# A written-out schedule for the last group's later layers, instead of the common schedule of the main loop

**Profile.** How to read it: one execution, slowest core, us unless ns; L and a number is a source line. 1 busy time by engine, 2 the same in 40 slices (tenths; PEclk the granted TensorE clock), 3 DMA queues, 4 the chain that set the end, 5 groups by cost and what they waited for, 6 DMA issues and landing times.

```text
span 1446.1 us, 26994 instructions
## 1 busy us (share of the span) xinstructions
PE 1361.2 (94%) x10607; PEld 1193.6 (83%) x10607; DVE 757.0 (52%) x2296; ACT 758.7 (52%) x2073; POOL 73.8 (5%) x114
## 2 busy tenths in 40 slices
PE   7799999999999999999999999999999999999666
PEld 7688879888888889888898889888898889887545
DVE  6544555446555465446555465455555455544523
ACT  3275667465465645465464655465463654564111
POOL 2000000010001000010000000010000100010000
PEclk9899999999999999999999999999999999999767
DMA  8211522132122311232112311213121121211000
GB/s 294 91 62 74 132 103 74 45 103 88 46 73 74 117 60 45 74 103 88 45 60 87 94 67 45 88 62 115 45 74 58 61 88 59 74 59 45 15 0 15
DMA packets 51436, 108.49 MB, mean 75 GB/s; under 512 B 8208, under 2 KB 31984, under 8 KB 50672
## 3 DMA queue, kind: packets, MB, share of 16 engines
q1 hardware_dynamic: 51312, 106.77, 22.3%
HBM read 89.98 MB, written 16.78 MB: 74 GB/s over the span
## 4 chain that ended last, share of the span: by engine, by line
PE 83%; DVE 10%; ACT 5%; issue 1%; DMA 0%; SPq 0%; DVEq 0%
PE bank L113 56%; PE bank L942 7%; PE bank L952 5%; PE bank L917 3%; PE bank L1045 3%; PE bank L931 2%; PE bank L1057 2%; ACT xn L708 1%; DVE least L1340 1%; DVE logit L1338 1%; PE bank L1005 1%; PE bank L907 1%; PE bank L1082 1%; DVE pt L1324 1%; ACT expo L683 1%
## 5 line engine op out<-in xcount | busy, mean ns | idle before, releaser
L1329 DVE SCALAR_TENSOR_TENSOR ao_lo<-bank,vecs,ao_hi 128x512 fp32r<-128x512 f32 x128 | 96.0, 750 | 195.4 <-ACT ao_hi L677 194.2
L113 PE MATMUL bank<-sv,ct_hi 128*128 128x256 f32 x1024 | 197.2, 291 | 0.0
L113 PE MATMUL bank<-so,ao_hi 128*128 128x256 f32 x1024 | 192.2, 286 | 0.0
L677 ACT ACTIVATE ao_hi<-bank,vecs 128x512 fp32r<-128x512 f32 x128 | 87.8, 686 | 180.1 <-PE bank L942 180.0
L683 ACT ACTIVATE expo<-logit,least 128x64 f32<-128x64 f32 x512 | 171.3, 337 | 19.2 <-DVE least L1340 19.2
L113 PEld LDWEIGHTS bank<-so,ao_hi 128*128 128x128 f32 x1024 | 163.4, 189 | 11.0 <-issue 3.4
L113 PEld LDWEIGHTS bank<-sv,ct_hi 128*128 128x128 f32 x1024 | 157.2, 190 | 0.5 <-issue 0.5
L702 ACT ACTIVATE q_sb<-bank,qbias,qscale 128x512 f32<-128x512 f32 x128 | 99.5, 778 | 97.5 <-PE bank L113 97.1
L113 PE MATMUL bank<-so,ao_lo 128*128 128x256 f32 x512 | 143.4, 280 | 0.0
L113 PE MATMUL bank<-sv,ct_lo 128*128 128x256 f32 x512 | 143.2, 280 | 0.0
L1338 DVE TENSOR_TENSOR logit<-bank,rr 128x256 f32<-128x256 f32 x128 | 54.2, 424 | 158.4 <-PE bank L952 158.3
(11 more groups left out here) (216 smaller groups left out, 2801.6 us busy)
## 6 DMA issues: line engine op xcount, KB each, us to landing
sv<-v_scratch SPq DMA_DIRECT2D x56, 512.0 KB, 3.4
so<-o_scratch SPq DMA_DIRECT2D x56, 512.0 KB, 3.2
xin<-in_x_dram SPq DMA_DIRECT2D x8, 512.0 KB, 5.3
cin<-in_ctx_dram SPq DMA_DIRECT2D x32, 128.0 KB, 4.8
xres<-in_x_dram SPq DMA_DIRECT2D x8, 512.0 KB, 4.3
c_scratch<-cs SPq DMA_DIRECT2D x8, 512.0 KB, 5.0
v_scratch<-sv SPq DMA_DIRECT2D x8, 512.0 KB, 2.9
o_scratch<-so SPq DMA_DIRECT2D x8, 512.0 KB, 2.6
```

Of the source, the lines that this page charges most:

```text
L113: last = pe.matmul(out, lhs[a], rhs[b], start=start and n == 0, stop=stop and n == 2, **kw)
L677: act.activation(ao_hi[:, :], pv_ps[:, :], ACT.Identity, bias=vecs[:, 4 * H + h % H:4 * H + h % H + 1]).then_inc(ao_hi_ready.sem, 1)
L1329: dve.scalar_tensor_tensor(out=ao_lo[:, :], in0=pv_ps[:, :], scalar=vecs[:, v:v + 1], in1=ao_hi[:, :].bitcast(F32), op0=ALU.add, op1=ALU.s ...
```

**Starting point.**

| what | value |
|---|---|
| time, median of 3 | 1443.72 us (1442.48 to 1445.31) |
| the profiled execution's own time | 1447.98 us |
| its span | 1446.1 us |
| TensorE matmul busy | 1361.2 us (94%) |
| VectorE busy | 757.0 us (52%) |
| ScalarE busy | 758.7 us (52%) |
| chain that ended last, by engine | PE 83%, DVE 10%, ACT 5%, issue 1% |

**Computes.**

```python
def reference(x, ctx_2048, g_xattn, g_ffn, ...):
    x = x + jnp.tanh(g_xattn[0]) * _L0_xattn_ref(_layernorm(x), ctx_2048, ...)   # x1
    x = x + jnp.tanh(g_ffn[0]) * _L0_ffn_ref(_layernorm(x), ...)                 # x2
    x = x + jnp.tanh(g_xattn[1]) * _L1_xattn_ref(_layernorm(x), ctx_2048, ctx_2048)  # x3
    x = x + jnp.tanh(g_ffn[1]) * _L1_ffn_ref(_layernorm(x), ...)                 # y
    return x

# _L0_ffn_ref: base plus the two best of eight low-rank experts
    base = x_flat @ W.T + b
    topk_logits, topk_idx = jax.lax.top_k(x_flat @ gate_w.T + gate_b, 2)
    gates = jax.nn.softmax(topk_logits, axis=-1)
    delta_all = jnp.einsum('ner,eor->neo', jnp.einsum('nd,erd->ner', x_flat, lora_A), lora_B)
# _L1_xattn_ref
    score = jax.nn.sigmoid(jnp.einsum('bdn,bdm->bnm', Q, K) / sqrt(dk))
    out = jnp.einsum('bvn,bnm->bvm', V, score)
# _L1_ffn_ref: the best of eight experts
    gate = jnp.argmax(prob, axis=-1)
    h = jnp.einsum('nd,erd->ner', xf, A) * mask[:, :, None]
    y = jnp.einsum('ner,eor->no', h, Bw) * SCALING * prob_sel
```

**Patch.** The last group (LAST, 7) and the one before it (NEXT, 6) get places of their own. In body 7 the later layers of group 6 run up to a head sooner, and the choice of its experts (third normalisation, turned tokens, gate logits) stands in body 7 and the first steps of body 8 instead of body 8. After four steps of body 8 every engine leaves the loop for a function `end()`, which writes out its order: group 7's layers, with group 6's expert products between them, and with idle products (`awake`: a product of weights already there, whose result is not used) where TensorE waits. In `end()` the banks of the attention are used too, each with the read that it must wait for. A normalisation is divided: VectorE does tiles 0 and 1, ScalarE 2 and 3. The mixture's dense part is made before its low-rank part. The last group's tokens are kept in another tile (xin), and its output is stored in two halves.

```diff
...
+    LAST, NEXT = NG - 1, NG - 2
+    newest[0], newest[1] = (x1_ready, LAST, 0), (x1_ready, LAST, 1)
+    newest[2], newest[3] = (pj_read, LAST, 3 * H - 2), (pj_read, LAST, 3 * H - 1)
+    newest[4], newest[5] = (l_ready, LAST, H - 1), (ao_ready, LAST, H - 1)
+    END = [(NEXT, CHOICE[0:2], (6, 7)), (NEXT, CHOICE[2:4], (6, 7)),
+           (NEXT, [("h", t, "T", hm_ready) for t in range(NT)], (2, 3, 4, 5)),
+           (LAST, MIXTURE, (6, 7, 0, 1)),
+           (NEXT, [("hm", t, "T", hmt_ready) for t in range(NT)], (2, 3, 4, 5)),
+           (LAST, [("lora", j, "S", x2_ready) for j in range(2)], (6, 7)), (LAST, [("xg", 0, "S", xgt_ready)], (0,)),
+           (LAST, CONTEXT, (1, 0, 6, 7, 2, 3, 4, 5, 1, 0)), (NEXT, [("y", j, "T", y_ready) for j in range(2)], (6, 7)),
+           (LAST, CHOICE, (2, 3, 4, 5)), (LAST, [("h", t, "T", hm_ready) for t in range(NT)], (1, 0, 6, 7)),
+           (LAST, [("hm", t, "T", hmt_ready) for t in range(NT)], (2, 3, 4, 5)),
+           (LAST, [("y", j, "T", y_ready) for j in range(2)], (1, 0))]
+    for g, uses, where in END:
+        for (name, i, _, read), bank in zip(uses, where):
+            HOME[name, i, g] = banks[bank], newest[bank]
+            newest[bank] = (read, g, i)
...
+    def tokens(g):
+
+        return xin if g == LAST else x2
+
+    def chosen(g, t):
+
+        return v_sb[:, t // 2, 2 * (t % 2):2 * (t % 2) + 2, :].rearrange("p a n -> p (a n)") if g >= NEXT else hm[:, t % 2, :]
+
+    def turned_rows(g, t):
+        if g >= NEXT:
+            return [v["q"][:, 0, t * C1:(t + 1) * C1].rearrange("p (k n) -> p k n", k=CT1) for v in (w_hi, w_lo)]
+        return [v[:, t % 2, :, :] for v in hmt]
...
-    AFF_AT = {(12, "b"): 0, (12, "d"): 1, (13, "b"): 2, (13, "d"): 3}
+    CHOICE_AT = {"xn3": (0, "a"), ("xt3", 0): (1, "b"), ("xt3", 1): (1, "c"), ("lg", 0): (1, "e"), ("lg", 1): (2, "b"),
+                 "choice": (2, "b"), "ex1": (2, "c"), "scale": (2, "d")}
+    AT = {"x2 moments": (10, "a"), "x2 variances": (10, "e"), "x2 scales": (11, "a"), "xn2": (11, "e"),
+          ("aff", 0): (12, "b"), ("aff", 1): (12, "d"), ("aff", 2): (13, "b"), ("aff", 3): (13, "d"),
+          ("att", 0): (14, "b"), ("att", 1): (14, "d"),
+          "x3 moments": (14, "e"), "x3 variances": (15, "a"), "x3 scales": (15, "c")}
+    LAST_AT = {"x2 moments": (10, "a"), "x2 variances": (10, "b"), "x2 scales": (10, "c"), "xn2": (10, "d"),
+               ("aff", 0): (11, "b"), ("aff", 1): (11, "d"), ("aff", 2): (12, "b"), ("aff", 3): (12, "d"),
+               ("att", 0): (13, "b"), ("att", 1): (13, "d"),
+               "x3 moments": (13, "e"), "x3 variances": (14, "a"), "x3 scales": (14, "b")}
+    LAST_CHOICE_AT = {"xn3": (14, "c"), ("xt3", 0): (15, "b"), ("xt3", 1): (15, "d"), ("lg", 0): (15, "e"),
+                      ("lg", 1): (H, "c"), "choice": (H + 1, "e"), "ex1": (H + 1, "e"), "scale": (H + 2, "e")}
+
+    def choices_of(b):
+
+        regular = [(b - 2, CHOICE_AT)] if "T" in parts_of(b) else []
+        return regular + ([(NEXT, LAST_CHOICE_AT)] if b >= LAST else [])
...
     def _(pe):
...
+        def mixture_base(dst, t):
+            for c in range(DC):
+                three(pe, dst[:, t % 2 * D:(t % 2 + 1) * D], [v[:, c, t * P:(t + 1) * P] for v in x2t],
+                      [v[:, c, :] for v in w0t], start=c == 0 and t % 2 == 0, stop=False, skip_group_check=True)
+
+        def mixture_lora(dst, t):
+            return three(pe, dst[:, t % 2 * D:(t % 2 + 1) * D], [v[:, t * P:(t + 1) * P] for v in xgt],
+                         [v[:, :] for v in b0t], start=False, stop=True, skip_group_check=True)
...
+        def awake(bank, n):
+
+            for _ in range(n):
+                pe.matmul(bank[:, :], w0t[0][:, 0, 0:P], w0t[0][:, :, :].rearrange("p c d -> p (c d)"),
+                          start=True, stop=True)
+
+        def end():
+            for t in range(NT):
+                expert_rows(NEXT, t)
+            pe.wait_ge(scales[0].sem, scales[0].count(LAST, 0))
+            awake(take("xt1", 0, LAST), 3)
+            pe.wait_ge(xn_half[0], 1)
+            turned(LAST, "xt1", 0, xn, xt1_full)
+            pe.wait_ge(xn1_ready.sem, xn1_ready.count(LAST, 0))
+            turned(LAST, "xt1", 1, xn, xt1_full)
+            awake(take("xa", 0, LAST), 4)
+            for j in range(2):
+                mixture_rows(LAST, j)
+            for t in range(NT):
+                expert_turned(NEXT, t)
+            dst = [take("lora", j, LAST) for j in range(2)]
+            for t in range(NT):
+                mixture_base(dst[t // 2], t)
+            gated_rows(LAST)
+            awake(take("aff", 0, LAST), 5)
+            pe.wait_ge(xgt_ready.sem, xgt_ready.count(LAST, 0))
+            for t in range(NT):
+                last = mixture_lora(dst[t // 2], t)
+                if t % 2:
+                    last.then_inc(lora_full.sem, 1)
+            awake(take("aff", 0, LAST), 4)
+            pe.wait_ge(x2_ready.sem, x2_ready.count(LAST, 1))
+            awake(take("aff", 0, LAST), 14)
+            pe.wait_ge(scales[1].sem, scales[1].count(LAST, 0))
+            awake(take("aff", 0, LAST), 3)
+            for t in range(NT):
+                affinity(LAST, t)
+            for j in range(2):
+                second_attention(LAST, j)
+            for j in range(2):
+                expert_out(NEXT, j)
+            pe.wait_ge(scales[2].sem, scales[2].count(LAST, 0))
+            awake(take("xt3", 0, LAST), 3)
+            pe.wait_ge(xn_half[2], 1)
+            turned(LAST, "xt3", 0, xn, xt3_full)
+            pe.wait_ge(xn3_ready.sem, xn3_ready.count(LAST, 0))
+            turned(LAST, "xt3", 1, xn, xt3_full)
+            awake(take("lg", 0, LAST), 4)
+            for j in range(2):
+                gate_logits(LAST, j)
+            for t in range(NT):
+                expert_rows(LAST, t)
+            expert_turned(LAST, 0)
+            expert_turned(LAST, 1)
+            expert_out(LAST, 0, (0,))
+            expert_turned(LAST, 2)
+            expert_out(LAST, 0, (1,))
+            expert_turned(LAST, 3)
+            expert_out(LAST, 1)
...
-        for b in (NG - 1, NG, NG + 1):
-            for h in range(H):
-                step(b, h)
+        for h in range(H):
+            step(LAST, h)
+        for h in range(OUT_LAG):
+            step(NG, h)
+        end()
...
     def _(dve):
...
+        def normalise_half(n, src):
+            dve.wait_ge(scales[n].sem, scales[n].count(LAST, 0))
+            for t in range(2):
+                last = dve.tensor_scalar(xn[:, t, :], src[:, t, :], rstd2[:, t:t + 1], shift2[:, t:t + 1],
+                                         ALU.mult, ALU.add)
+            last.then_inc(xn_half[n], 1)
...
+        def scales_at_once(s, n, src):
+            later_stats(src)
+            later_variances()
+            later_scales(s, n)
+            normalise_half(n, src)
+
+        def end():
+            x = tokens(LAST)
+            first_residual(LAST, 0)
+            first_residual(LAST, 1)
+            dve.wait_ge(x1_ready.sem, x1_ready.count(LAST, 1))
+            scales_at_once(LAST, 0, xres)
+            for t in range(3):
+                chosen_expert(NEXT, t)
+            for j in range(2):
+                turned_low(LAST, "xt1", j, xt1_hi_ready, xt1_ready)
+            chosen_expert(NEXT, 3)
+            context_sum(LAST)
+            for j in range(2):
+                mixture_logits(LAST, j)
+            mixture_choice(LAST)
+            mixture_weights(LAST)
+            gated_low(LAST)
+            dve.wait_ge(x1b_ready.sem, x1b_ready.count(LAST, 0))
+            for j in range(2):
+                residual(LAST, "lora", j, lora_full, tg[:, 2:3], xres, x2_ready)
+            dve.wait_ge(x2_ready.sem, x2_ready.count(LAST, 1))
+            scales_at_once(LAST, 1, x)
+            for t in range(NT):
+                expert_low(NEXT, t)
+            dve.wait_ge(x2c_ready.sem, x2c_ready.count(LAST, 0))
+            for j in range(2):
+                residual(LAST, "att", j, att_full, tgh[:, 0:1], x, x3_ready)
+            dve.wait_ge(x3_ready.sem, x3_ready.count(LAST, 1))
+            scales_at_once(LAST, 2, x)
+            for j in range(2):
+                residual(NEXT, "y", j, y_full, tg[:, 3:4], x2, y_ready)
+            for j in range(2):
+                turned_low(LAST, "xt3", j, xt3_hi_ready, xt3_ready)
+            for j in range(2):
+                expert_logits(LAST, j)
+            expert_choice(LAST)
+            expert_scale(LAST)
+            chosen_expert(LAST, 0)
+            chosen_expert(LAST, 1)
+            expert_low(LAST, 0)
+            chosen_expert(LAST, 2)
+            expert_low(LAST, 1)
+            chosen_expert(LAST, 3)
+            expert_low(LAST, 2)
+            residual(LAST, "y", 0, y_full, tg[:, 3:4], x, y_ready)
+            expert_low(LAST, 3)
+            residual(LAST, "y", 1, y_full, tg[:, 3:4], x, y_ready)
...
     def _(act):
...
+        def end():
```

(146 more changed lines are left out.)

224 lines of the change are left out of this document (117 added, 107 removed).

**Outcome.** The edit saved 2.8% of the run time.

The changed kernel takes 1404.67 us (median of 4, 1403.63 to 1406.48) against 1444.51 us for the kernel before in the same runs: ratio 0.9722, 95% interval 0.9704 to 0.974, or 39.8 us less. The forecast was 1412 us, 32 us less. The profiled executions took 1447.98 and 1404.73 us, with spans of 1446.1 and 1403.0; that of before lies 3.5 us above its median, so the two traces differ by 43.1 us, 3.3 more than the medians.

What follows compares the result with a forecast made beforehand. TensorE was taken to bound the kernel up to 1319 us, then one dependent chain in the last group; gains of 13, 8, 8 and 6 us sum to 35, less 3 given back: 1443.7 - 32 = 1412 us, range 1402 to 1424.

Steps and rivals of the forecast that it cites:

- The kernel is bounded by TensorE up to 1319 us: Main part of the kernel: TensorE always busy; behind it one dependent chain through the last group's later layers, TensorE half idle.
- The other group's experts moved into waits: Up to the first normalisation: experts of the group before leave TensorE's order around the last output product, freeing about 13 us.
- Second stretch 8 us: First to second normalisation, 30.2 us: fewer mixture products in the chain, halved normalisation 1, higher clock about 2; together 8 us.
- Third stretch 8 us: Second to third normalisation, 26.5 us: pipelined affinities 4 to 5, second attention 2.5, halved normalisation 1; together 8 us.
- Third normalisation to the end 6 us: Last 31.8 us: normalisation 1, clock 3 to 4, more banks 1; together 6 us.
- 3 us given back: Tail chain: 3 us lost to the other group's masks and residuals in VectorE's queue and idle products outlasting a wait.
- The way to slower: Last body: group 6's layers make TensorE wait, idle products delay the chain, clock still falls; 1448 us, slower 0.02.
- the sum before the give-back: Whole tail: the gains of the four stretches added up to 35 us, before 3 us were taken off.

**Why the forecast had the direction and the range, and where it missed.**

The main cause of the 39.8 us: the end of the kernel is one dependent chain through the last group's layers, and the change takes time out of it in three ways, by order, clock and banks. In the traces the chain lost 10.8 us up to the first normalisation, 9.8 to the second, 12.9 to the third and 6.1 behind it. These are its marks in four traces, in us: the last context split (VectorE's split of the last group's context into high and low parts, where its heads begin), the last query product of the main loop, the ends of the Newton steps of the three normalisations (the scales; start of the last instruction), and the last residual.

| stretch | before | before, with idle products alone | the new order alone | changed kernel |
|---|---|---|---|---|
| last context split to last query product | 155.0 | 155.1 | 159.7 | 158.3 |
| last query product to first scales | 38.8 | 37.2 | 24.8 | 24.8 |
| first to second scales | 30.2 | 25.4 | 30.4 | 20.4 |
| second to third scales | 26.5 | 20.3 | 26.7 | 13.6 |
| third scales to last residual | 28.0 | 25.5 | 26.8 | 22.5 |
| time, median | 1443.9 to 1444.6 | 1430.9 | 1431.1 | 1404.7 |

- **The order** (with the idle products, the affinities' eight banks, the divided normalisation and the early dense part all taken back) is worth 13.5 us. In its trace the stretch from the last query product to the first scales is 14.0 us shorter, but the last body's heads are 4.7 us longer, so 9.3 us net; 1.2 us lie behind the third scales. From the first to the third scales it is as long as before, to 0.2 us each, though these stretches now hold the other group's masks and 64 of its products: that work is hidden there.
- **The clock.** Idle products alone, put in the old order, gave 12.9 us, most of it behind the first scales (4.8, 6.2 and 2.4 us in the three stretches of its trace). Affinities in rounds of 2.10 us came down to 1.1, the second attention from 6.31 to 3.70.
- **More banks** for the affinities: with two banks in the otherwise changed kernel the time was 1411.6 us, 6.9 more, 5.0 for the waits on tanh between the rounds and 1.8 because the clock was at half at the start of the second attention behind them.
- The rest is smaller: undivided normalisations cost 2.3 us by the medians, within the spread of the runs. Two things were not run alone: the choice of group 6's experts drawn forward into the last body, and the dense part before the gating. Before, 36 products (6.71 us) stood in front of the last mixture residual; now 6 show in the chain, 0.98 us.

Order alone and idle products alone sum to 26.4 us, the whole change gives 39.8; the rest is banks, divided normalisation and dense part. These and the idle products stand in for each other in part. Idle products were worth 12.9 us in the kernel before, but only 7.0 in the changed one, where without them the clock came back during the stream of 32 affinities (the second attention behind it took 3.63 us). Banks, divided normalisation and early dense part together took 19.5 us off the new order without idle products (1431.1 to 1411.6). Taken singly out of the changed kernel the parts cost 7.0, 6.9 and 2.3 us, and the dense part 3.6 by an estimate (36 products took 4.57 us at full clock, 0.98 of it is left), about 20 in all; taken out together they cost 26.5.

Point by point:

- *The kernel is bounded by TensorE up to 1319 us, and behind that by a chain in which TensorE idles at a low clock.* Right: before, TensorE was busy 15.10 of 30.20 and 14.60 of 26.50 us in the second and third stretch at mean clocks of 0.61 and 0.56; now 18.14 of 20.40 and 13.27 of 13.30 at 1.00.
- *The other group's experts moved into waits free 13 us ahead of the first normalisation, with 2 us more in the last full body counted in.* Two too high: the stretch is 14.0 us shorter, and the last body's heads take 3.2 us longer (158.28 us for 155.04 from the last context split to the last query product), which leaves 10.8. The pieces did stand in the chain, but the way was only half told: the forecast had them in TensorE's order around the last output product. From the last query product to the x1 residual the change gained 3.2 us, just what the last body lost: the residual began 177.35 us after the last context split in both traces (at 1340.90 and 1337.44 us). The whole gain lies behind it: the first scales were done 16.6 us after its start, now 5.9. Before, VectorE had statistics and Newton steps at fixed places in its queue, behind the other group's masks, low parts and residuals, and so waited for that group's products. Here it stops between two Newton steps for such a residual (kernel before, VectorE in order of time):

```profile
1353.36 0.17 DVE L72 TENSOR_SCALAR rstd<-ntmp 128x4 int32<-128x4 int32 x1
1354.91 0.75 DVE L1421 SCALAR_TENSOR_TENSOR x<-bank,tg,x 128x512 f32<-128x512 f32 x1 [1.39 <-PE bank L113]
1355.58 0.15 DVE L77 TENSOR_TENSOR ntmp<-rstd 128x4 f32<-128x4 f32 x1
```

With the experts ahead of the first turn again, those 5.9 us became 13.4, and the kernel took 1413.1 us, 8.4 more.
- *Second stretch 8 us, of it about 5 for products taken out of the chain, 2 for the clock in the mixture's rows and 1 for the normalisation.* Measured 9.8: 5.7 for the products (6.71 to 0.98 us), 2.5 for the rows (5.38 to 2.88) and 1.0 for the normalisation by the run with undivided ones. Idle products alone, in the old order, gave 4.8.
- *Third stretch 8 us, of it 4 to 5 for the affinities, 2.5 for the second attention and 1 for the normalisation.* It measured 12.9, and the affinities are the term that was mis-sized. The second attention gave 2.7. The affinities gave 8.9 (12.64 to 3.72 us): the forecast priced the waits between the rounds, which are 5.0 us by the run with two banks, and left out that the 2.10 us products of each round would run at full clock as well, 3.9 us more.
- *Third normalisation to the end 6 us.* Measured 6.1 in the two traces (31.8 to 25.7 us, to the end of the span).
- *3 us given back to VectorE's queue and to idle products that outlast a wait.* Far less was lost. Three masks held VectorE about half a microsecond longer than the first turned low part wanted. Three idle products stood in front of the affinities for 0.98 us, but the divided normalisation needed 0.73 us of that anyway; and group 6's 48 output products, 5.88 us, ended 0.12 us before VectorE had the halves of the third normalisation.
- *The way to slower: layers drawn forward make TensorE wait in the last full body.* The body did lengthen, by 3.2 us, against an estimate of 2, with one wait of 1.9 us on a ScalarE copy that a normalisation had pushed back; the stretches behind it, up to the last residual, are 42.2 us shorter together.

So the sum before the give-back was 35 us and measured 39.8, with 4.4 of the difference in the affinities, and the 3 us held back were not needed.

The Trainium skill, "TensorE: Matmul & The Clock Gate", section "A second HAM failure mode: psum-queue depth-cycling", describes TensorE idling for short times between groups of products as it cycles through banks, often enough that its clock goes up and down, so that the throughput suffers from what the fall and rise cost between bursts. The trace here agrees in part, with one fall: with the affinities in two banks TensorE waited three times for about 1.2 us, the clock was then at half for 3.5 us, and 0.83 over the 10 us from 1370 us, against 1.00 from the affinities to the second attention's end with eight banks.

The Trainium skill, "Perfetto Trace Analysis", section "Matmuls", asks for independent groups of products to go round different PSUM banks, so that emptying one overlaps the next group's products. The runs agree, with the numbers of this case: 3.72 us with eight banks and 8.74 us with two, from the first affinity to the second attention.

**What to carry to other kernels.**

When the main loop ends and one chain is left, write that end out by itself. Put other work where the chain waits on another engine (64 products and four masks cost next to nothing in the second and third stretch here), do not let it stand in front of the chain on any queue, VectorE's least of all, and spread the chain's own rounds over all the banks that are free. Then price each product at both clocks: in the two middle stretches of this chain the mean granted clock was 0.61 and 0.56, and idle products in the waits alone were worth 12.9 us of 1444. Changes that close waits and changes that hold the clock replace each other in part (idle products were worth 7.0 us once the waits were closed), so taking them out one by one shows less than they do together: measure both.

**What the runs showed of the hardware.**

The clock also fell where TensorE had almost no idle time: it was busy 13.27 of 13.30 us from 1363.70, and 4.41 of 4.50 us from 1376.00. In the changed kernel 24 gate-logit products ran without a gap from 1380.55 us, at full clock; 0.6 us into the expert rows behind them the granted clock went to half, and stayed there for 3.3 us. TensorE's instructions in order of time (start us, us):

```profile
1383.11 0.25 PE L113 MATMUL bank<-g1t_hi,x2t_lo 128*128 128x8 f32 x1
...
1383.77 0.55 PE L113 MATMUL bank<-a1t_hi,x2t_lo 128*128 128x512 f32 x1
1384.11 0.63 PE L113 MATMUL bank<-a1t_hi,x2t_hi 128*128 128x512 f32 x1
...
1386.67 0.63 PE L113 MATMUL bank<-a1t_hi,x2t_hi 128*128 128x512 f32 x1
...
1387.41 0.39 PE L113 MATMUL bank<-a1t_hi,x2t_lo 128*128 128x512 f32 x1
```

The group of 48 products took 10.05 us in the changed kernel, without idle products and with two banks alike, 9.81 us with the experts ahead, but 8.52 us in the run with undivided normalisations. No run varied the gate logits, so why the clock fell behind them stays open.

In the last body of the main loop the changed kernel has one wait of TensorE, of 1.9 us (1310.56 to 1312.42). The clock stayed at 1.00 behind it there, and also in the traces without idle products and with undivided normalisations, and the body took 158.3 us. With two banks, with the order alone and with group 6's experts ahead, the same wait was followed by 3.5 to 4 us in which the clock fell to half, with TensorE busy throughout, and the body took 159.7 to 159.8 us. This is the stretch in the trace with two banks (length, PE, PEld, DVE, ACT, POOL, clock, DMA, GB/s):

```profile
1313.00:1316.50 3.50, 3.50 (x28) 3.02 (x27) 1.74 (x4) 1.99 (x6) 0.00 (x0) 0.51 0.39 153
```

None of these edits touches that body. So one such fall can make 1.5 us between two single traces that is not the edit's, and 1.5 of the 4.7 us by which the last body was longer with the order alone are of this kind. Why the fall comes in three of the six traces is open.
